# Turning a raw adjacency straight from its float words, and a new order at the end of the attention layer

**Trace summary.** One profiled execution on the slowest core, in us unless ns is written; L12 is line 12 of the kernel. 1 busy time (PEld: TensorE's weight loads), 2 busy tenths in 40 slices (PEclk: granted clock), 3 DMA queues, 4 the chain that ended last, 5 costly groups with the idle time before them and its releaser, 6 DMA issues. The chain is left out here.

```text
span 984.6 us, 12997 instructions
## 1 busy us (share of the span) xinstructions
PE 907.0 (92%) x4964; PEld 506.3 (51%) x4964; DVE 619.8 (63%) x1494; ACT 435.3 (44%) x583; POOL 83.1 (8%) x184
## 2 busy tenths in 40 slices
PE   0659999999999999999999999996699999999995
PEld 0445555655454445554555455575345555585553
DVE  4777687777799567577675877663532343343556
ACT  3545242521466677686876868677200000010000
POOL 0000011001410000010100101000100000000112
PEclk9989999999999999999999999999799999999998
DMA  7885546440001001010010000000000000000012
GB/s 285 271 305 225 232 154 263 180 109 12 1 17 22 1 1 11 1 12 1 1 11 1 1 6 1 1 1 1 3 1 1 1 1 1 1 1 1 22 44 75
DMA packets 20776, 56.07 MB, mean 57 GB/s; under 512 B 7661, under 2 KB 16491, under 8 KB 17387
## 3 DMA queue, kind: packets, MB, share of 16 engines
q1 hardware_dynamic: 20714, 55.24, 16.8%
HBM read 51.81 MB, written 3.42 MB: 56 GB/s over the span
## 5 line engine op out<-in xcount | busy, mean ns | idle before, releaser
L695 PE MATMUL sum<-adj_t,xs 128*128 128x512 fp8e4 (+1 forms) x1064 | 245.1, 367 | 0.0
L817 PE MATMUL sum<-zone,xs 128*128 128x512 f16 (+1 forms) x1092 | 232.0, 364 | 1.7 <-DVE zone L1210 1.7
L1210 DVE TENSOR_TENSOR zone<-zone 128x1024 f16<-128x1024 f32 (+1 forms) x91 | 104.3, 1147 | 102.7 <-ACT zone L509 102.5
L817 PEld LDWEIGHTS sum<-zone,xs 128*128 128x128 f16 x1092 | 106.7, 98 | 114.2 <-issue 2.1
L800 PE MATMUL sum<-adj_t,xs 128*128 128x512 fp8e4 (+1 forms) x728 | 158.9, 364 | 0.0
L1042 DVE CAST adj_t<-quad 128x512 fp8e4<-128x512 bf16 x169 | 111.0, 684 | 48.2 <-PE quad L684 47.4
L695 PEld LDWEIGHTS sum<-adj_t,xs 128*128 128x128 f16 x1064 | 98.8, 99 | 77.0
L509 ACT ACTIVATE zone<-zone 128x1024 f16<-128x1024 f32 (+1 forms) x91 | 90.1, 990 | 107.2 <-PE sum L817 96.4
L1200 DVE SCALAR_TENSOR_TENSOR zone<-zone,columns,adj_t 128x512 f32<-128x512 f32 (+1 forms) x182 | 120.7, 705 | 0.2
L450 ACT ACTIVATE zone<-slb,columns 128x512 f32<-128x512 f32 (+1 forms) x182 | 114.5, 677 | 0.7
L684 PE MATMUL quad<-idb,zone 128*128 128x128 bf16 x676 | 69.7, 230 | 46.4 <-ACT zone L426 36.8
(11 more groups left out here) (144 smaller groups left out, 740.1 us busy)
## 6 DMA issues: line engine op xcount, KB each, us to landing
zone<-in_adj_dram SPq DMA_DIRECT2D x25, 1663.5 KB, 8.5
out_dram<-x SPq DMA_DIRECT2D x6, 512.0 KB, 2.9
x<-in_x_dram SPq DMA_DIRECT2D x2, 1024.0 KB, 7.9
slb<-sl_rows SPq DMA_DIRECT2D x6, 256.0 KB, 4.2
zone<-in_adj_dram SPq DMA_DIRECT2D x1, 1455.6 KB, 10.0
x<-in_x_dram SPq DMA_DIRECT2D x1, 1152.0 KB, 8.2
sl_rows<-columns SPq DMA_DIRECT2D x26, 0.5 KB, 6.4
bias<-in_L_gnn_b_dram SPq DMA_DIRECT2D x3, 128.0 KB, 3.9
```

Of the source, the lines that this page charges most:

```text
L695: ins = mm(bank[:, f, 0:width], parts[:, 2 * q + mi, part, f * P:(f + 1) * P], adj_t[:, 2 * q + mi, start:start + width], start=(is_first ...
L817: ins = mm(PA[:, f, 0:width], xs[:, 2 * q + mi, part, f * P:(f + 1) * P], wr[:, g % WRS, wpart, mi, 0:width], start=(q == 0 and mi == 0 an ...
L1210: v.tensor_tensor(wr[:, g % WRS, 1, :, 0:width], wf[:, g % WFS, :, 0:width], wr[:, g % WRS, 0, :, 0:width], ALU.subtract).then_inc(w_low, 1)
```

**Timings so far.**

| what | value |
|---|---|
| time, median of 3 | 987.66 us (987.61 to 988.39) |
| profiled execution: its own time, its span | 986.38 us, 984.6 us |
| TensorE busy, share of the span | 907.0 us, 92% |
| VectorE, ScalarE, GpSimd busy | 619.8, 435.3, 83.1 us |
| mean granted TensorE clock | 0.986 of full speed |
| first scaled block of x on ScalarE starts | 17.30 us |
| first transpose on TensorE starts | 27.15 us |
| first cast of a row block to bf16: ScalarE busy, mean of 26 | 2969 ns |

**Computes.**

```python
x = layernorm(x + heads(adj @ (x @ W)) + b)             # layer 0: plain sums
x = layernorm(x + attention(x, adj, adj, ...))          # layer 1: plain and exp-weighted sums, gates
x = layernorm(x + (A @ (x @ W + b)) / A.sum(axis=0)[:, None])     # layer 2
x = layernorm(x + norm_adj(adj + eye) @ mlp(x))         # layer 3; norm_adj needs the row sums of adj
```

**Patch.** Layer 0 no longer casts. The four raw float32 row blocks stay in SBUF, and the transposes read the upper 16-bit word of each float32 (`rawh`, a stride of two words). The work goes by pairs of row blocks: 13 sweeps of 13 steps with targets 256 wide, and in each step one quad two steps ahead and then eight 256-wide matmuls. The quads are copied to `adj_t` by VectorE (even ones) and ScalarE (odd ones). The first pair is loaded in halves, so that the first quads need only its left half. The finishing of a pair lies on VectorE at fixed places of the next pair's 13 steps. Row sums now come from one more column of a weight matrix in attention's products, and GpSimd takes their roots pair by pair. In attention the degrees are moved forward (7 in the first chunk, 9 in each of the next five), and the units at its end are ordered anew on ScalarE and VectorE. The diff, cut (removed functions are in the listing above):

```diff
...
-        raw = zone[:, 0:4 * NP].bitcast(F32).rearrange("p (s n) -> p s n", s=2)
-        rawb = zone[:, 4 * NP:8 * NP].rearrange("p (s n) -> p s n", s=4)
+        raw = zone[:, 0:8 * NP].bitcast(F32).rearrange("p (s n) -> p s n", s=4)
+        rawh = zone[:, 0:8 * NP].rearrange("p (s n two) -> p s n two", s=4, two=2)
...
+            def row_block(k, lo=0, hi=N):
+                wait(sp, quad_done, Q * (k // 2 - 1) if k > 3 else 0)
+                slot = (k + 2) % 4
+                if k < NB - 1:
+                    sp.dma_start(raw[:, slot, lo:hi], adj[k * P:(k + 1) * P, lo:hi]).then_inc(raw_loaded[slot], 16)
+                else:
+                    sp.dma_start(raw[0:TAIL_A, slot, 0:N], adj[k * P:k * P + TAIL_A, :]).then_inc(raw_loaded[slot], 16)
+                    sp.dma_start(raw[TAIL_A:TAIL, slot, 0:N], adj[k * P + TAIL_A:N, :]).then_inc(raw_loaded[slot], 16)
+            for k in range(2):
+                sp.dma_start(raw[:, k + 2, 0:NP // 2], adj[k * P:(k + 1) * P, 0:NP // 2]).then_inc(half_loaded[k], 16)
+            row_block(0, NP // 2, N)
+            row_block(1, NP // 2, N)
             for k in range(2):
                 sp.dma_start(w02[:, k, 0:D].rearrange("p (h e) -> p h e", h=HEADS),
-                              w0[:, k * P:(k + 1) * P, :].rearrange("h p e -> p h e")).then_inc(w_loaded, 16)
+                              w0[:, k * P:(k + 1) * P, :].rearrange("h p e -> p h e")).then_inc(w0_loaded, 16)
+            sp.dma_start(bias02[:, :], b0.rearrange("h e -> (h e)").partition_broadcast(P)).then_inc(w0_loaded, 16)
+            for k in range(2, 6):
+                row_block(k)
...
             sp.dma_start(wg[:, :, 0:D], w_gcn.rearrange("(k p) o -> p k o", p=P)).then_inc(late_loaded, 16)
...
+            def degree_roots(p):
+                two = slice(2 * p, 2 * p + 2)
+                pool.wait_ge(rows_summed, p + 1)
+                column(g.tensor_scalar(r3[:, two], rowsum[:, two], 1.0, None, ALU.add))
+                column(g.tensor_scalar(r3b[:, two], r3[:, two], 1e-30, None, ALU.max))
+                column(g.tensor_tensor(out=r3x[:, two], in0=r3b[:, two], in1=mhalf[:, 0:2], op=ALU.pow))
+                column(g.tensor_scalar(r3b[:, two], r3[:, two], 0.0, None, ALU.is_gt))
+                column(g.tensor_tensor(out=r3[:, two], in0=r3x[:, two], in1=r3b[:, two], op=ALU.mult))
...
+            def keep(k):
+                h, q = divmod(k, Q)
+                act.wait_ge(quad_done, k + 1)
+                a.activation(adj_t[:, 2 * q:2 * q + 2, h * NARROW:(h + 1) * NARROW],
+                             turned[:, k % 2, 0:WIDE].rearrange("p (m n) -> p m n", m=2), ACT.Copy,
+                             saturate=False).then_inc(kept[k % 2], 1)
+            def take_zt0(h):
+                act.wait_ge(step_done, Q * (h + 1))
+                wait(act, prod_done, 2 * h - 2)
+                a.activation(zt[:, :, h % 2 * NARROW:(h % 2 + 1) * NARROW], sums0[h % 2], ACT.Copy).then_inc(zt_ready, 1)
...
+            def layer0():
+                for q in range(0, 3):
+                    x_high(xs, q, mxc[:, 3:4])
+                for k in range(0, Q * HALVES):
+                    h, q = divmod(k, Q)
+                    if k % 2 == 1:
+                        keep(k)
+                    if h == 0 and q + 3 < Q:
+                        x_high(xs, q + 3, mxc[:, 3:4])
+                    if h > 0 and q == 2:
...
-                    k = 8 * c + q - 4
-                    if 4 <= q < 12 and c > 0 and k - 8 < 2 * NB:
-                        degrees(k - 8)
+                    if c == 0 and q >= 6:
+                        degrees(q - 6)
+                    if 0 < c < CH - 1 and q >= 4:
+                        degrees(7 + 9 * (c - 1) + q - 4)
             layer1()
+            unit_parts(STEPS)
             take_z(CH - 1)
+            unit_parts(STEPS + 3)
+            unit_parts(STEPS + 5)
             take_ut(CH - 1)
...
                     later(EARLY, Q - 3, 2 * NB - 6)
-                    for k in range(8 * (CH - 1), 2 * NB):
-                        degrees(k)
-                    for n in range(STEPS, STEPS + 6):
-                        unit_parts(n)
                     later(Q - 3, Q - 2, 2 * NB - 4)
...
+            def quads(k):
+                h, q = divmod(k, Q)
+                slots = [(2 * h + j + 2) % 4 for j in range(2)]
+                if k == 0:
+                    pe.wait_ge(half_loaded[0], 16)
+                    pe.wait_ge(half_loaded[1], 16)
+                if q == 0 and h > 0 or k == 6:
+                    for j, slot in enumerate(slots):
+                        pe.wait_ge(raw_loaded[slot], 16 * ((2 * h + j) // 4 + 1 + (2 * h + j == NB - 1)))
+                wait(pe, kept[k % 2], k // 2)
                 for j in range(2):
                     for mi in range(2):
-                        blockm = rawb[:, 2 * hp + j, bass.ds((2 * q + mi) * P, P)]
-                        ins = nc.tensor.transpose(turned[:, bank, mi * NARROW + j * P:mi * NARROW + (j + 1) * P],
-                                                  blockm, idb[:, :])
+                        m = 2 * q + mi
+                        ins = nc.tensor.transpose(turned[:, k % 2, mi * NARROW + j * P:mi * NARROW + (j + 1) * P],
+                                                  rawh[:, slots[j], m * P:(m + 1) * P, 1], idb[:, :])
                 ins.then_inc(quad_done, 1)
 
...
+            def products0(h):
+                pe.wait_ge(zt_ready, h + 1)
+                pe.wait_ge(w0_loaded, 16 * 3)
+                wait(pe, y_done, 2 * h)
+                for b in range(2):
+                    at = (h % 2 * 2 + b) * P
                     for k in range(2):
-                        ins = mm(prodv[:, b, :], zt[:, k, (b0 + b) * P:(b0 + b + 1) * P], w[:, k, :],
-                                 start=(k == 0), stop=(k == 1))
+                        ins = mm(prodv[:, b, :], zt[:, k, at:at + P], w0v[:, k, :], start=(k == 0), stop=(k == 1))
                     ins.then_inc(prod_done, 1)
...
+            quads(0)
+            quads(1)
+            for k in range(0, Q * HALVES):
+                h, q = divmod(k, Q)
+                if k + 2 < Q * HALVES:
+                    quads(k + 2)
+                if h == 0:
+                    pe.wait_ge(xs_ready, q + 1)
+                if q == 0:
+                    wait(pe, zt_ready, h - 1)
+                pe.wait_ge(kept[k % 2], k // 2 + 1)
+                sum_step(sums0[h % 2], xs, q, h * NARROW, NARROW, q == 0, q == Q - 1)
+                if h > 0 and q == 4:
+                    products0(h - 1)
+                if h == 4 and q == 7:
+                    weights_first()
+                if h == 5 and q == 7:
+                    weights_second()
+                if h in (6, 7) and q == 7:
+                    center_sums(h - 6)
...
+            def keep(k):
+                h, q = divmod(k, Q)
+                dve.wait_ge(quad_done, k + 1)
+                v.tensor_copy(adj_t[:, 2 * q:2 * q + 2, h * NARROW:(h + 1) * NARROW],
+                              turned[:, k % 2, 0:WIDE].rearrange("p (m n) -> p m n", m=2), saturate=False).then_inc(kept[k % 2], 1)
...
+            def dots_of(h):
+                return {5: (0, 1), 6: (2, 3), 7: (4,), 8: (5, 6), HALVES - 1: (HALVES - 3, HALVES - 2)}.get(h, (h - 2,) if h > 8 else ())
+            def layer0_parts(h, q):
+                if q == 0 and h == 1:
+                    input_scaled()
+                if q == 5 and h > 0:
+                    residual0(h - 1)
+                    variances(2 * h - 2, 2 * h - 2)
+                if q == 7 and h > 0:
+                    shift_rows(2 * h - 2, h - 1)
...
+                if h == 5 and q == 9:
+                    weights_copied()
+                if h in (6, 7) and q == 9:
+                    center_weights(h - 6)
+                if q == 10:
+                    for pair in dots_of(h):
+                        dots0(pair)
...
+            x_low(xs, 0, 0, mxc[:, 3:4])
+            x_low(xs, 1, 0, mxc[:, 3:4])
+            for k in range(0, Q * HALVES):
+                h, q = divmod(k, Q)
+                if k % 2 == 0:
+                    keep(k)
+                if h == 0 and q + 2 < Q:
+                    x_low(xs, q + 2, 0, mxc[:, 3:4])
+                layer0_parts(h, q)
+                if h == HALVES - 1:
+                    if q == 0:
+                        weight_bias(GROUPS[0], GROUPS[1])
+                    if q == 7:
+                        mask(0)
+                    if q == 11:
+                        mask(1)
+                        low(0)
+            for q in range(0, 4):
+                x_low(xs, q, Q, XS)
...
+            unit_parts(STEPS + 1)
+            unit_parts(STEPS)
+            unit_parts(STEPS + 2)
+            unit_parts(STEPS + 3)
+            gate_dots(HALVES - 1)
+            unit_parts(STEPS + 5)
             for q in range(EARLY, Q - 3):
                 x_low(xs, q, 2 * Q, XS)
```

(199 more changed lines are left out.)

129 lines of the change are left out of this document (64 added, 65 removed).

**After the run.** New time over old: 0.9824, so faster.

The changed kernel took 970.44 us (median of 4; 968.45 to 971.45) and the kernel before 987.63 us (median of 4): 17.2 us less, ratio 0.9824 with a 95% interval of 0.9806 to 0.9842.

The account below looks back on a forecast made before the run. The prediction took TensorE to bound the kernel in layer 0 and to idle 14.3 us at attention's end; 987.7 - 5 (layer 0) - 3 (attention's start) - 16 (its end) was given as near 962 us, stated as 961, range 938 to 977.

Parts of the forecast that it names:

- 16 us at attention's end: Attention's end: degrees and late orders leave the path, saving nearly the 14.3 us gap and about 2 us of low clock.
- 5 us in layer 0: Layer 0, stalls included, ends near 260 us, 5 us earlier than before.
- Attention's start: Start of attention: one product and one wait fewer save about 3 us.
- Layer 0 without waits: Layer 0 if nothing stalls: first sweep about 17 us, twelve more 192 us, weight preparation about 4 us, end at 231.5 us.
- the rival that priced them at double: Layer 0's transposes: reading every second word costs double, 0.23 us more in 169 quads, about 1000 us; slower given 0.06.
- What the waits give back: Layer 0: TensorE waits behind VectorE's residual and statistics, about 25 us over twelve sweeps and 4 us more in the last.
- The rival, that a look-ahead of two steps between two copying engines is too short by itself: Layer 0, split-finish run's own forecast: waits move to other steps, time stays within 5 us of 970 us; no chance given.
- The step that failed: Layer 0's end near 260 us, from 231.5 us without stalls plus waits of about 25 and 4 us.

**Why the prediction was right in its sum, and wrong in layer 0.**

The forecast was 961 us within 938 to 977, as a saving of 16 us at attention's end, 3 us at its start and 5 us in layer 0. These terms make 963.7 us and not the "near 962" that the prediction wrote; the slip is small beside the range. The kernel takes 970.44 us, 17.2 us less than the 987.63 before.

**Main cause of the outcome: the new order at attention's end.** With only this end set back (ScalarE's degree passes, which sum the kept adjacency, and the finishing units where they were, layer 0 new) the kernel takes 987.58 us, 1.0007 of the kernel before with an interval of 0.9994 to 1.002. So the end is worth all of the gain, 17.1 us, and the new layer 0, with the shorter start of attention, nothing that can be measured. TensorE's gap between attention and layer 2 shrank from 14.35 to 1.36 us, and the low clock behind it went with it, another 1.9 us. The kernel before, TensorE behind the gap and the clock of the 5.5 us that follow (0.65; 1.00 at the same work after):

```profile
697.47 2.06 PE L785 MATMUL quad<-wg,zt 128*128 128x258 f32 x4 [14.35 <-DVE zone L1257]
697.50:703.00 5.50, 5.50 (x17) 4.42 (x18) 0.00 (x0) 0.28 (x1) 0.00 (x0) 0.65 0.00 0
```

(The 0.66 that the prediction took for this clock is that of the gap itself.) The term was forecast as "nearly the 14.3 us, and about 2 us of the low clock", 16 us; gap and clock measured 14.9 us. The rest of the 17.1 is about 2.3 us of idle time in the last attention chunk, which was not forecast: two waits there, 1.57 and 1.55 us before, became one of 0.86, and they are back when the end is set back. Two moves share the gap: with the degree passes kept forward and only the old order of the units put back the kernel takes 977.91 us, the gap is 8.11 us and the last chunk has one wait of 0.87. In the kernel before, four degree passes stood between 683.49 and 690.21 us on ScalarE ahead of a tanh that TensorE's last product waited for.

**Attention's start: forecast 3 us, right.** The first step with its wait went from 6.16 us (265.43 to 271.59) to 5.17 us (266.95 to 272.12), though at a lower mean clock (0.83), and one product of 1.7 us fewer is left there: 2.7 us. With the 2.3 us of the last chunk the stretch from attention's first sum to the gap is 4.9 us shorter in all.

**Layer 0 without waits: forecast to end at 231.5 us, right.** A step (four transposes and eight matmuls) measures 1.09 us, as worked out from the transposes and half-width matmuls of the kernel before. Take the waits for VectorE's copies (27.9 us) and the low clock (about 5.7 us, below) off the measured end at 266.95 us and 233 us are left. The pieces fit too: the first sweep ends near 36.5 us, forecast 35.5. Against the 265.4 us of the kernel before this is a real gain; its first transpose started 10 us later (27.15 against 17.15 us), and behind that TensorE waited another 20 us in layer 0, 9.7 of them for ScalarE's casts, so attention's end was not its only idle stretch behind the start. These 30 us are most of the 32 gained; no run shows them apart. Turning from every second 16-bit word costs nothing: four transposes take 0.22 us up to the first matmul, from 23.53 to 23.75 us, against 0.23 us from packed bf16. So the rival that priced them at double, near 1000 us, is out. The Trainium skill, page "SBUF — State Buffer", section "Door 1: The DMA port swizzle (why `[64,N]` ≈ `[32,N]`)", gives, for SBUF accesses in general, 8 bf16 elements as how far one can stride for free; this trace agrees for a stride of two.

**What the waits give back: forecast 29 us, measured 26.2 us behind the first step.** The prediction said that residual and statistics, in one piece behind the product, hold up VectorE's next copy, and that TensorE, with its transposes only two steps ahead of the matmuls that use them, covers only one or two steps of it: waits of 1.3 or 2.4 us by turns (its own terms give 1.2 and 2.3). The trace has 1.12 (once 1.48) and 2.22 us by turns, in odd and even sweeps (in even ones the step with the product's residual belongs to ScalarE's copies, so VectorE owes the very next one). The amount of work is not the reason: VectorE is busy for only about 10 of 20 us there (10.69 from 160 to 180). The piece between two copies is. With the residual at step 6, statistics at step 8 and shift at step 10 the kernel takes 951.82 us; with the shift at step 12 and two groups of dot products apart as well, 942.19 us, 28.3 us below the changed kernel, with 8.6 us of waits for VectorE instead of 27.9. That VectorE sits idle until the product comes (42.6 us in all ahead of these pieces) is not what costs: with the pieces apart it still sits idle for 31.7 us there, and TensorE's waits at these places in sweeps 1 to 11 are 0.16 us or none. In odd sweeps the piece's length alone was altered (the residual still starts when the product ends), and the wait fell from 1.12 to 0.16 us; in even sweeps the copy that is owed also goes ahead of the residual, and which of the two took the 2.22 us away is open. The rival, that a look-ahead of two steps between two copying engines is too short by itself, is refuted: the look-ahead and the two engines are the same in these runs. What is left of the waits stands mostly at the start (1.75 us) and in the last sweep, which was not changed (2.22, 1.34 and 1.29 us).

**The step that failed: the forecast counted each wait at its own length.** Layer 0 was to end near 260 us and ends at 266.95. Behind three of the six waits of 2.22 us, and behind the one of 2.67 us, the granted clock falls: 0.61, 0.56, 0.58 and 0.57 as the mean of the next 4 us. That is (1 - 0.61) x 4 us and so on, 1.6 to 1.7 us each, 6.7 us in all, of which about 1 us falls into attention, so 5.7 us in layer 0. The prediction used the low clock for the long gap at attention's end and left it out for the many short ones. With the finish in pieces, when these waits were gone but for the last sweep, no stretch of 4 us from 24 us to layer 0's end was under 1.00. Why three of the six equal waits cost this and three did not stays open. So layer 0's change gained about 32 us (265.4 to 233) and gave back 33.6 us, 27.9 in waits for VectorE's copies and 5.7 in clock.

Taken together: 5 us forecast as gained in layer 0 and 1.5 us lost make 6.5 us, nearly all of the 6.7 us between the 963.7 us of the forecast's terms and 970.44. The terms at attention missed by less than 1 us together (forecast 19, measured 19.8), and that is in part luck: the 2.3 us in the last chunk, which were not forecast, made up for 1.4 us by which gap, clock and start fell short. The trace's parts come from one execution, of 968.45 us; single executions go from there to 971.45.

**What to carry to other kernels.**

In a pipeline of transposes, copies and matmuls, the engine that copies must not be given a piece of other work longer than the look-ahead: the copy behind the piece comes late, and TensorE waits. Here 2.6 us in one piece cost up to 2.22 us a sweep, and the same work in two pieces, placed a step later, 0.16 us or none. Read this from TensorE's waits for the copies and from the length of the piece ahead of the late copy. The engine's busy share (half here) does not show it, and neither does its idle time ahead of the piece, which stayed (42.6 us, then 31.7) when the waits went. And when the last unit of a stage gates the next one, look for work on its engines that nobody needs yet: four degree passes there stood for 6.7 us, and moved forward they took 6.2 us off the gap (14.35 to 8.11) and 2.3 us off the waits ahead of it.

**What the runs showed of the hardware that was not expected.**

In the changed kernel the granted clock of TensorE fell behind waits as short as 2.22 us, but not behind each: behind those that ended at 100.54, 142.13 and 254.41 us (0.61, 0.56, 0.58 over the next 4 us), and not behind the equal ones that ended at 64.50, 181.80 and 218.36 us (1.00). Behind waits of 1.0 to 1.6 us it did not fall in this trace. Nor does the work settle it: in the run with the same layer 0 and the old end of attention, the wait of the same work that ended at 102.07 us left the clock at 1.00, while those that ended at 142.00 and 254.63 us lowered it to 0.58 again; and with the finish in pieces even the 2.67 us ahead of the layer's last sum left it at 1.00. The Trainium skill, page "TensorE: Matmul & The Clock Gate", section "What's actually happening", says that the gate follows how busy the engine has been of late and that its looking is not tied to the kernel's own start; the trace agrees in that waits of one length differ in their outcome.
